# The order of the three products in a down step of a mixture of experts

## The edit

A down step no longer waits for the low part at its head. It waits for the high part, does the two products that read the high part (with the low and then the high part of w2), waits for the low part, and does the third.

```diff
@@ -1285,11 +1285,12 @@
                 wait(pe, ot_copied, u - 1)
                 pe.wait_ge(c_in[s], 16 * u + (32 - 16 * s))
                 pe.matmul(ps_o[s][:, :], v.b2_parts[:, :], v.c_parts[s][:, :], start=True, stop=False)
+            pe.wait_ge(hi_done, t + 1)
+            hi, lo = v.g_hi[e % R], v.g_lo[e % R]
+            pe.matmul(ps_o[s][:, :], v.w2_lo[:, e, :], hi[:, :], start=False, stop=False)
+            pe.matmul(ps_o[s][:, :], v.w2_hi[:, e, :], hi[:, :], start=False, stop=False)
             pe.wait_ge(lo_done, t + 1)
-            hi, lo = v.g_hi[e % R], v.g_lo[e % R]
-            pe.matmul(ps_o[s][:, :], v.w2_hi[:, e, :], hi[:, :], start=False, stop=False)
-            pe.matmul(ps_o[s][:, :], v.w2_hi[:, e, :], lo[:, :], start=False, stop=False)
-            pe.matmul(ps_o[s][:, :], v.w2_lo[:, e, :], hi[:, :], start=False, stop=(e == E - 1)).then_inc(o_done, 1)
+            pe.matmul(ps_o[s][:, :], v.w2_hi[:, e, :], lo[:, :], start=False, stop=(e == E - 1)).then_inc(o_done, 1)
```

## What the kernel has to compute

```python
combine = jnp.zeros((N, E), tokens.dtype).at[jnp.arange(N)[:, None], re].set(rw)   # top 2 of 8
out = tokens
for e in range(E):
    h = jax.nn.gelu(tokens @ w1[e] + b1[e], approximate=False)
    y = h @ w2[e] + b2[e]
    out = out + combine[:, e:e + 1] * y
```

## Baseline

| what | value |
|---|---|
| median of 3 runs | 954.29 us (953.29 to 954.32) |
| the profiled execution, its own time | 954.83 us |
| span in its profile | 953.1 us |
| TensorE matmul busy | 895.1 us (94%) |
| VectorE busy | 645.7 us (68%) |
| ScalarE busy | 517.2 us (54%) |
| down step's first matmul (line 1290), 256 times | 107.4 us busy, 420 ns mean |
| TensorE matmul idle ahead of line 1290 | 5.5 us, 5.4 of it until the low part (`g_lo`, line 1371) |

### Profiler output for the unedited kernel

How to read it: one execution, slowest core, us unless ns; L and a number is a source line. 1 busy time by engine, 2 the same in 40 slices (tenths; PEclk the granted TensorE clock), 3 DMA queues, 4 the chain that set the end, 5 groups by cost and what they waited for, 6 DMA issues and landing times.

```text
span 953.1 us, 15352 instructions
## 1 busy us (share of the span) xinstructions
PE 895.1 (94%) x4446; PEld 723.6 (76%) x4446; DVE 645.7 (68%) x1558; ACT 517.2 (54%) x899; POOL 311.8 (33%) x312
## 2 busy tenths in 40 slices
PE   4766799999999999999999979999999999999996
PEld 3765588888887888878888757777777777777774
DVE  3986644756877733242424388888888888888886
ACT  3665232344444321222111378888888888888885
POOL 0699235555575634374443320000000000000000
PEclk9996899999999999999999999999999999999999
DMA  9983255686584346866776765777777777777771
GB/s 285 321 255 125 100 203 206 254 279 204 188 281 163 100 164 250 274 243 250 259 265 252 283 210 185 263 263 264 264 263 263 262 265 267 268 268 269 268 268 44
DMA packets 93022, 222.98 MB, mean 234 GB/s; under 512 B 8856, under 2 KB 59568, under 8 KB 81072
## 3 DMA queue, kind: packets, MB, share of 16 engines
q1 hardware_dynamic: 86752, 211.59, 63.1%
q0 software_dynamic: 2560, 8.39, 2.2%
q10 hardware_dynamic: 3664, 2.43, 0.9%
HBM read 157.89 MB, written 64.49 MB: 233 GB/s over the span
## 4 chain that ended last, share of the span: by engine, by line
PE 81%; DVE 7%; POOL 4%; issue 4%; ACT 2%; DMA 1%; DVEq 0%; ACTq 0%; POOLq 0%
PE bank L913 11%; PE bank L915 11%; PE bank L914 11%; PE bank L1290 7%; PE bank L1277 6%; PE bank L1292 6%; PE bank L1291 6%; PE bank L1279 6%; PE bank L1278 6%; POOL col_sum L543 3%; PE bank L858 2%; PE bank L330 2%; DVE y_lo L699 2%; PE bank L1298 1%; PE bank L1287 1%
## 5 line engine op out<-in xcount | busy, mean ns | idle before, releaser
L1366 DVE TENSOR_TENSOR gated<-c_all,act_h 128x512 f32<-128x512 f32 x256 | 177.4, 693 | 50.5 <-ACT act_h L1328 47.4
L1328 ACT ACTIVATE act_h<-bank,b_sb 128x512 f32<-128x512 f32 x256 | 176.4, 690 | 63.0 <-PE bank L1279 56.2
L1371 DVE TENSOR_TENSOR g_lo<-gated,g_hi 128x512 fp32r<-128x512 f32 x256 | 175.1, 684 | 0.2
L1335 ACT ACTIVATE g_hi<-gated 128x512 fp32r<-128x512 f32 x256 | 159.2, 622 | 4.3 <-DVE gated L1366 4.3
L1262 POOL DMA_DIRECT2D out<-fin x32 | 24.3, 761 | 372.4 <-DVE fin L1379 367.3
L913 PE MATMUL bank<-y_hi,stage 128*128 128x512 f32 x256 | 111.7, 436 | 3.1 <-DVE y_lo L699 3.1
L1290 PE MATMUL bank<-g_hi,w_hi 128*128 128x512 f32 x256 | 107.4, 420 | 5.5 <-DVE g_lo L1371 5.4
L1002 POOL TENSOR_TENSOR rstd<-var_eps,neg_half 128x4 f32<-128x4 f32 x32 | 48.9, 1527 | 180.0 <-DVE var_eps L1039 179.3
L1277 PE MATMUL bank<-z_e,w_hi 128*128 128x512 f32 x256 | 103.8, 405 | 1.2 <-ACT act_h L1328 1.2
L913 PE MATMUL bank<-y,stage 128*128 128x512 f32 x256 | 104.5, 408 | 0.0
L1007 POOL TENSOR_SCALAR z<-x,mv,rstd 128x128 f32<-128x128 f32 x128 | 102.7, 817 | 3.4
(11 more groups left out here) (118 smaller groups left out, 1582.2 us busy)
## 6 DMA issues: line engine op xcount, KB each, us to landing
c_all<-c_scratch SPq DMA_DIRECT2D x64, 1024.0 KB, 8.2
s_scratch<-stage SPq DMA_DIRECT2D x14, 2048.0 KB, 8.4
stage<-s_scratch SPq DMA_DIRECT2D x14, 2048.0 KB, 8.1
z_e<-z_scratch SPq DMA_DIRECT2D x32, 512.0 KB, 7.0
z_scratch<-z_hl SPq DMA_DIRECT2D x31, 512.0 KB, 2.7
x_raw<-in_x SPq DMA_DIRECT2D x32, 256.0 KB, 7.7
x_res<-in_x SPq DMA_DIRECT2D x32, 256.0 KB, 7.2
r_e<-res_scratch SPq DMA_DIRECT2D x32, 256.0 KB, 2.7
```

The source lines that it names most:

```text
L1328: act.activation(v.act_h[e % R][:, :], ps_h[e % 2][:, :], ACT.Gelu, bias=v.b1_sb[:, e:e + 1]).then_inc(gelu_done, 1)
L1335: act.activation(v.g_hi[e % R][:, :], v.gated[e % R][:, :], ACT.Copy).then_inc(hi_done, 1)
L1366: dve.tensor_tensor(out=v.gated[e % R][:, :], in0=v.c_all[s][:, e, :], in1=v.act_h[e % R][:, :], op=ALU.mult).then_inc(gated_done, 1)
L1371: dve.tensor_tensor(out=v.g_lo[e % R][:, :], in0=v.gated[e % R][:, :], in1=v.g_hi[e % R][:, :].bitcast(FP32), op=ALU.subtract).then_inc(lo ...
```

## On the chip

New time over old: 0.9951, so close to no change.

The changed kernel takes 948.86 us (median of 6 runs, 948.75 to 949.63) against 953.63 us for the kernel before, measured beside it (6 runs, 952.96 to 954.32): 4.77 us less, a ratio of 0.9951 with a 95% interval of 0.9941 to 0.9962. The execution in its profile took 949.63 us, with a span of 947.9 us (before 953.1). TensorE's mean granted clock is 0.986 in both traces.

The account below looks back on a forecast made before the run. TensorE was taken to bound the kernel where the change acts. From 954.3 us, minus 3.3 for the stops and 1.0 for the first units and last step, plus 1.8 for the new wait, came 951.8 us, range 949.2 to 955.0.

Parts of the forecast that it names:

- TensorE bounds the stage of the experts, so only closer starts count: Between 700 and 800 us matmuls cover all 100 us; time is gained only where TensorE's starts, about 0.23 us apart, move closer.
- One stop of 0.11 us in each unit, 3.3 us in all, goes: At a down step behind the low part, 0.11 us lost once a unit goes; over some 30 units 3.3 us gained.
- The first units and the last step give 1 us: At the experts' start (5.4 us idle behind the low part) and the kernel's last step, two products fill stops: 1 us gained.
- The new wait costs 1.8 us, a bit over half of 0.09 us once a unit: One more wait per down step, hidden in a full stream, charged once a unit at a bit over half of 0.09 us: 1.8 us.
- The strongest way to the other side, a wait that costs in every step: Extra wait unhidden: 0.09 us once a unit plus 0.02 us in each of 256 steps, giving 957.9 us; chance of slower 0.18.

## Review

### Why the prediction was right or wrong

The main cause of the 4.8 us is one stop of TensorE in each unit of 512 tokens, at the down step of expert 6. Before, the whole step waited for the low part, which was there only about 0.06 us before the first matmul was due. So the weights of that matmul weren't loaded during the matmul before, and the start behind it came 0.34 us later instead of 0.23. With products of the high part in front the stop is gone, and a unit takes 12.01 us instead of 12.16, 4.1 us over 29 units. Three runs bear it out: with the products in the new order but the wait left at the head, the 25 waits of the stretch from 600 to 900 us all stayed and nothing was gained (956.5 us against 954.9 for the kernel before, measured beside it); with the old order and only one product ahead of the wait, the whole gain came (949.8 us against the same 954.9, 12.01 us a unit); and with the new form in the step of expert 6 alone a unit fell to 12.03 us and the kernel by 2.8 us, to 953.1 us.

The prediction said 951.8 us, 949.2 to 955.0. It had the direction and the mechanism of the gain, but not the price of the wait; the 948.86 us measured lie below the range. Point by point:

- *TensorE bounds the stage of the experts, so only closer starts count*: right. Between 700 and 800 us it is covered in both traces, and the gain is 441 matmuls in place of 437.
- *One stop of 0.11 us in each unit, 3.3 us in all, goes*: the mechanism was right, the size short. A unit lost 0.14 us. The stop itself accounts for 0.10 to 0.11 of it (0.33 to 0.34 us instead of 0.23); the rest came after it, as starts that stood about 0.233 us apart instead of 0.227. In the unit whose stop the timeline of before shows, it was 2.66 us from the matmul at the stop to the last one ahead of the bias product, and in the kernel after 2.50.
- *The first units and the last step give 1 us*: about right. The first two units gave 0.3 us and the end 0.5, though TensorE's idle time behind the low part fell by 2.5 us. In the last down step the third product began 0.62 us after the low part was there (944.91 to 945.53), and after the change 0.07 us (940.17 to 940.24).
- *The new wait costs 1.8 us, a bit over half of 0.09 us once a unit*: this is the step that failed. In the changed kernel the start after the bias product comes 0.42 us after it, as before (0.43), and the third product 0.23 us after the second, so the new wait costs nothing. The 0.09 us had been read off as the difference between a late start with a wait and a late start without one, with no case at hand in which only the number of waits differs. The late start with a wait was the one behind the bias product, which has 24 rows and not 128, so the two starts differed in more than the wait. The run with the extra wait put at the head and nothing else changed made that case: still 0.43 us after the bias product.
- *The strongest way to the other side, a wait that costs in every step*: it didn't come about. With the extra wait alone the kernel did take 2.7 us more, but of this the trace shows 0.05 us a unit, 1.3 us in all, and it lies at the stop behind the low part; the rest isn't placed. In the steady units the price of a second wait was paid where the engine had stopped, and the change had taken that place away.

Without the charge for the wait the sum would have been 950.0 us, and with 0.14 us in each of 29 units 949.2. Counted from the median measured beside the changed kernel, 953.63 us instead of 954.29, that is 948.5, and 948.86 was measured.

Why it is expert 6: VectorE adds the residual (0.68 us) between the low part of expert 5 and the gate product of expert 7, and the low part of expert 6 comes behind both. This is read from the order of its work in the traces and wasn't tried.

That weights are loaded ahead shows in the timeline: where no wait is in the way, a weight load of 0.19 us starts with the matmul before it. The Trainium skill, page "TensorE: Matmul & The Clock Gate", section "Step-by-step: what each phase is for", says that a weight load is pulled ahead of matmuls in flight when its rows of the array don't conflict with theirs or it goes to the background weight buffer, and that the matmuls themselves keep their order. The trace agrees that loads run ahead: in the changed kernel the load of expert 6 at 698.95 starts with the matmul ahead of its own. In the kernel before, the load behind the low part started only with its own matmul, at 701.09.

### What to carry to other kernels

Where a group of products needs two operands of different age, wait for the younger one as late as the order allows; a satisfied wait in a stream that never stops cost nothing here. A matmul that looks only just in time can still cost a tenth of a microsecond, so look at the distance of the start behind it and at the idle time of the weight load, not at the matmul engine's idle time, which was zero at these stops. Before a new wait is charged, find two places in the trace that differ in the wait alone, or run the kernel with nothing but the wait added.

### What was not expected of the hardware

After the stop in the kernel before, TensorE's next ten starts stood 0.233 us apart on average in the unit looked at, and not 0.227 as in the kernel after, though the clock granted was 1.00 in both from 700 to 800 us. A wait that was satisfied cost nothing behind the bias product (0.43 us with one wait or two), but 0.05 us ahead of one that held the engine. And a low part that was there 0.23 us before its step was due was not quite early enough: with the new form in the step of expert 6 alone, the weight load of the next step came 0.07 us late in each unit, which cost 0.02 us.
